# Layer-1 attention of a two-layer transformer kernel: block products on TensorE replaced by element-wise products on GpSimd and VectorE, with sums by ones-matrices

## The chip, the cores and the metric

The kernel runs on one core of a Trainium2 chip. The metric is the device time of one launch in microseconds (us). The kernel before took 2187.14, 2212.13 and 2214.79 us in three runs; the median is 2212.13 us.

## The reference

The input holds 16 sequence positions of 512 sequences with 128 features. Two layers follow each other; in each an attention and a feed-forward part read the same normalised input and are added to it. The part that is changed is the attention of layer 1: 16 heads of 8 features, over only 16 positions, with a relative term for keys and one for values.

```python
# T = 16 positions, B = 512 sequences, E = 128; H = 16 heads, d = 8
def _L1_attn_ref(query, in_proj_weight, in_proj_bias, rel_k_table, rel_v_table, out_w, out_b):
    qkv = einsum('tbe,fe->tbf', query, in_proj_weight) + in_proj_bias
    q, k, v = split(qkv, 3, axis=-1)
    q, k, v = (to_heads(q * d ** -0.5), to_heads(k), to_heads(v))   # (B * H, T, d)
    idx = clip(pos[None, :] - pos[:, None], -16, 16) + 16
    rel_k, rel_v = rel_k_table[idx], rel_v_table[idx]
    scores = einsum('nqd,nkd->nqk', q, k) + einsum('nqd,qkd->nqk', q, rel_k)
    probs = softmax(scores, axis=-1)
    attn = einsum('nqk,nkd->nqd', probs, v) + einsum('nqk,qkd->nqd', probs, rel_v)
    return einsum('tbe,fe->tbf', attn.transpose(1, 0, 2).reshape(T, B, E), out_w) + out_b

xn = layernorm(x);  x = x + L0_attn(xn) + L0_ffn(xn)      # L0_ffn: a gated recurrence over 16 steps
xn = layernorm(x);  x = x + L1_attn(xn) + L1_ffn(xn)      # L1_ffn: one of 8 experts for each token
```

## The kernel before

The program is a row of stages (one `nc.Block()` each); an engine enters the next stage when all have finished. Inside a stage each engine has its own list of instructions, written by hand, which it works off in order; semaphores make one wait for another. Batch b is one of the 16 positions with its 512 sequences, as 4 tiles (NST) of 128 partitions.

By the time of the profiled execution: projections and recurrence of layer 0 (0 to 290 us); attention of layer 0 (290 to 1022), whose value products go into four 32-column strips (L615); the output stage (1022 to 1147); routing and the projections of layer 1 (1147 to 1376); layer-1 attention with its start (to 1438), its main part (to 1900) and its output product (to 1935); the experts (to 2163); and gathering with the final sum (to 2251).

The output stage (L709 to L830) does, for each batch: the output product of layer 0 (`output`, L747, psB), sums on VectorE, the normalisation, four transpositions into psA (L758), a copy to XT on ScalarE (L787), a second copy in bf16 order (XB1, L789) and the router's products (L763, psR).

Routing and projections (L874 on) compute the experts' numbers and scatter the normalised tokens to `sorted_x` by 64 indirect DMAs on GpSimd (L1099). Queries, keys and relative terms are computed in 32 groups, split into three bf16 parts each and written to `q1_parts`, `k1_parts` and `r1_parts` in DRAM.

Layer-1 attention runs over 32 groups (4 quarters of the sequences times 8 pairs of heads) in a skewed loop, `skewed1`. A product multiplies 128 rows with 128 columns, 16 positions of 8 sequences each, and only the products of a sequence with itself are wanted, the diagonal blocks; 104 contracted rows hold the bf16 parts and a mask. Scores are computed once for their maxima (L1256, VectorE L1389) and once transposed (L1273) with the maxima as further rows, which SP writes into the stack by DMA (`put_maxima`, L1192). ScalarE takes exponentials (L1340) and splits them into two fp16 parts with GpSimd (L1345, L1234); TensorE multiplies them with the values (L1288), and a small product adds the relative values (L1301). `load` (L1178, L1183, L1186) fetches the stacks of the group three ahead. At the end the result is transposed, multiplied by `out_w`, and added to X (L1453), while GpSimd adds `out_b` (L1239).

The experts gather, multiply and write to `sorted_y`; the last stage gathers from there (L1623) and adds to X (L1548).

## Time and profile before

| | |
|---|---|
| median of three runs | 2212.13 us |
| profiled execution: its own time (its span, 48891 instructions; no other time of it is listed) | 2251.3 us |
| TensorE busy | 1538.2 us (68%) |
| VectorE busy | 1340.0 us (60%) |
| ScalarE busy | 969.4 us (43%) |
| GpSimd busy | 638.9 us (28%) |

The profiled execution is 39 us longer than the median. Its busy shares are means over stages with different limits, so they say little on the stage that is changed; a table by stage says more. In the profile's rows PE is TensorE, PEld its weight load, DVE VectorE, ACT ScalarE, POOL GpSimd, SP the queue of DMA issues; L12 is a line of the kernel; PEclk is the granted TensorE clock as a share of 2.4 GHz.

### The profile page before, as it was taken

To read this page: it belongs to the slowest core of one execution; us is meant where nothing else is said; L and a number is where in the kernel's file an instruction comes from. 1 tells how busy PE (TensorE), PEld (TensorE's weight loads), DVE (VectorE), ACT (ScalarE), POOL (GpSimd) and SP (SyncE) were. 2 spreads that over 40 slices of the span, in tenths; PEclk is the share of its full clock that TensorE was granted. 3 is DMA by queue.
4 is the path that set the end of the run, shared out by engine and by line. 5 is a ranking of instruction groups with operands and counts; after the bars stand their busy time and mean duration, and the time that the engine had idled before them with its cause. 6 is when DMAs were issued, how large, how long until landed. Compare 5 with 4: busy or idle time off the path is not lost. (4 is left out here: it accounts for less than half of the span.)

```text
span 2251.3 us, 48891 instructions
## 1 busy us (share of the span) xinstructions
PE 1538.2 (68%) x15966; PEld 1072.7 (48%) x15967; DVE 1340.0 (60%) x3035; ACT 969.4 (43%) x2015; POOL 638.9 (28%) x606
## 2 busy tenths in 40 slices
PE   5677646777777677775642472588988898688830
PEld 3333323333333333334532342588888898566620
DVE  5445456777677677765751476587777865344421
ACT  3334324555455455552221472365555655344310
POOL 2334300000000000003427202366656658000046
PEclk8878867898889889896555686698888968899975
DMA  5666742224223422310002355544444540311123
GB/s 173 170 182 166 191 123 71 54 54 99 59 54 65 94 54 54 73 40 7 0 24 86 127 205 136 90 78 77 82 74 82 88 74 8 96 45 47 45 60 103
DMA packets 124113, 191.77 MB, mean 85 GB/s; under 512 B 27728, under 2 KB 104272, under 8 KB 111568
## 3 DMA queue, kind: packets, MB, share of 16 engines
q1 hardware_dynamic: 119312, 176.83, 33.2%
q0 software_dynamic: 4096, 8.40, 1.3%
q10 hardware_dynamic: 576, 4.72, 0.5%
q8 instruction: 94, 1.54, 0.3%
q14 instruction: 35, 0.29, 0.0%
HBM read 99.43 MB, written 84.93 MB: 82 GB/s over the span
## 5 line engine op out<-in xcount | busy, mean ns | idle before, releaser
L658 DVE TENSOR_REDUCE NM<-psS 128x1 f32<-128x512 f32 (+3 forms) x1024 | 429.8, 472 | 185.7 <-PE psS L580 178.3
L635 ACT ACTIVATE BIG<-psST 128x512 f32<-128x512 f32 (+1 forms) x768 | 362.1, 523 | 374.4 <-PE psST L604 372.7
L1234 POOL TENSOR_TENSOR HX<-HX 128x512 f16<-128x512 f32 x256 | 301.7, 1182 | 208.2 <-ACT HX L1345 207.7
L571 PE MATMUL psS<-BIG 48*128 48x512 bf16 (+3 forms) x1024 | 164.7, 334 | 208.8 <-DMA BIG<-v_stack 98.6
L1340 ACT ACTIVATE HX<-psST 128x512 f32<-128x512 f32 x256 | 152.9, 597 | 245.6 <-PE psST L1273 244.3
L1389 DVE TENSOR_REDUCE NM<-psS 128x4 f32<-128x512 f32 x256 | 174.6, 684 | 120.7 <-PE psS L1256 119.9
L553 POOL TENSOR_TENSOR BIG<-BIG 128x128 f32<-128x128 f32 x64 | 26.1, 407 | 711.0 <-DVE BIG L676 711.0
L571 PEld LDWEIGHTS psS<-BIG 48*128 48x128 bf16 x1024 | 51.4, 97 | 340.5 <-DVE NM L658 205.2
L1288 PE MATMUL psO<-HX,VG 128*128 128x128 f16 x2048 | 181.8, 240 | 35.5 <-DVE HX L1398 34.5
L615 PE MATMUL psO<-BIG 128*32 128x512 f32 (+3 forms) x2048 | 191.0, 470 | 0.0
L1288 PEld LDWEIGHTS psO<-HX,VG 128*128 128x128 bf16 x2048 | 145.4, 109 | 42.9 <-DVE HX L1398 40.9
L1301 PE MATMUL psF<-RV,HX 128*128 128x18 f32 x1024 | 162.2, 286 | 1.0 <-DVE BIG L1444 1.0
L598 PE MATMUL psST<-BIG 50*128 50x512 bf16 (+3 forms) x1024 | 155.3, 324 | 10.7 <-DMA BIG<-NP 5.0
L1345 ACT CAST HX<-HX 128x512 f16<-128x512 f32 x256 | 156.2, 611 | 0.0
L1301 PEld LDWEIGHTS psF<-RV,HX 128*128 128x128 f32 x1024 | 155.0, 225 | 1.3 <-issue 1.1
L1256 PE MATMUL psS<-BIG 104*128 104x128 bf16 x1024 | 114.5, 244 | 56.7 <-DMA BIG<-r_parts 51.6
L1623 POOL DMA_INDIRECT HX<-sorted_y,pos x64 | 61.4, 960 | 264.7 <-DMA sorted_y<-BIG 245.5
L1273 PE MATMUL psST<-BIG 107*128 107x128 bf16 x1024 | 113.9, 241 | 16.8 <-DMA BIG<-NP 16.5
L1595 PE MATMUL psGU<-BIG 128*128 x288 | 105.4, 489 | 22.3 <-issue 19.1
L1256 PEld LDWEIGHTS psS<-BIG 104*128 104x128 bf16 x1024 | 88.5, 124 | 65.4 <-DMA BIG<-r_parts 46.4
L1533 DVE SCALAR_TENSOR_TENSOR BIG<-BIG,psGU 128x352 f32<-128x352 f32 x72 | 37.5, 521 | 132.2 <-ACT BIG L1564 132.2
L576 PE MATMUL psS<-BIG 64*128 64x128 bf16 x1024 | 113.7, 236 | 0.0
(176 smaller groups left out, 2983.9 us busy)
## 6 DMA issues: line engine op xcount, KB each, us to landing
v_stack<-OT_all SPq DMA_DIRECT2D x16, 1024.0 KB, 4.8
BIG<-v_stack SPq DMA_DIRECT2D x16, 1024.0 KB, 13.2
BIG<-q_stack SPq DMA_DIRECT2D x32, 384.0 KB, 5.9
BIG<-k_stack SPq DMA_DIRECT2D x32, 384.0 KB, 9.2
r_parts<-r SPq DMA_DIRECT2D x24, 512.0 KB, 3.6
BIG<-q_parts SPq DMA_DIRECT2D x192, 64.0 KB
BIG<-k_parts SPq DMA_DIRECT2D x192, 64.0 KB
BIG<-r_parts SPq DMA_DIRECT2D x32, 384.0 KB
```

The costliest lines, as they stand in the source:

```text
L571: nc.tensor.matmul(psS[:, (2 * u + ab) % 3, c0:c1], QS[r, s, 2 * g + hp, qb * P:(qb + 1) * P], KS[r, s, 2 * g + hp, 0:(qb + 1) * P], start ...
L598: nc.tensor.matmul(psST[:, (2 * v + ab) % 3, c0:c1], KS[r, s, 2 * g + hp, kb * P:(kb + 1) * P], QS[r, s, 2 * g + hp, q0:S], start=True, st ...
L615: ins = nc.tensor.matmul(psO[GW * h:GW * (h + 1), q0:S], VG[:, s, kb, HG * g + h, :], PR[:, (v - 1 + h // 2) % PRING, h % 2, c0:c1], start ...
L635: nc.scalar.activation(PR[:, v % PRING, ab, 0:w], psST[:, (2 * v + ab) % 3, 0:w], ACT.Exp)\
L658: ins = nc.vector.tensor_reduce(NM[:, g % 2, n:n + 1], psS[:, (2 * u + ab) % 3, c0:c0 + (qb + 1) * P], AX.X, ALU.max, negate=True)
L1234: nc.gpsimd.tensor_tensor(P21[:, v % RING, :], PR1[:, v % RING, :], P11[:, v % RING, :], ALU.subtract).then_inc(p21_done, 1)
L1256: ins = nc.tensor.matmul(psS1[:, u % 2, n * P:(n + 1) * P], QS1[0:MROW, g, h, k, :], KS1[0:MROW, g, h, k, :], start=True, stop=True)
L1288: ins = nc.tensor.matmul(psO1[:, v // 2 % 2, n * P:(n + 1) * P], VG1[:, g, k, 64 * h:64 * h + P], part[:, v % RING, n * P:(n + 1) * P], st ...
L1301: ins = nc.tensor.matmul(psF1[:, t, :], OS1[:, v // GU1 % 2, t].rearrange("p k s -> p (k s)"), RV1[:, t, :], start=True, stop=True)
L1340: nc.scalar.activation(PR1[:, v % RING, :], psST1[:, v % 2, :], ACT.Exp).then_inc(exp1_done, 1)
L1345: nc.scalar.copy(P11[:, v % RING, :], PR1[:, v % RING, :]).then_inc(p11_done, 1)
L1389: nc.vector.tensor_reduce(NM1[:, g % 2, h * NBT + 4 * c:h * NBT + 4 * c + 4], psS1[:, u % 2, :].rearrange("p (k s) -> p k s", k=4), AX.X, ...
```

## The change

Queries, keys and values of layer 1 are computed in the output stage: for each batch three fp32 products of 512 columns from XT (psQKV), evacuated with their bias on ScalarE and stored to `qkv1` in DRAM, features on partitions. The split parts, the stacks and the copy XB1 go.

Routing and attention share one stage. Attention runs over 16 chunks n (quarter of the sequences bq, group g of 4 heads = 32 features); a chunk's partitions are 4 blocks c of 4 keys times 32 features, so that each partition holds one feature of the keys 4c to 4c + 3. For each of 4 query blocks q the elements are 4 queries t, 4 keys s and 128 sequences:

- ScalarE, `shifted_keys`: key plus its relative term (a bias that hangs on key minus query), one instruction for each of 7 diagonals, into KP (a ring of three).
- GpSimd: query times KP into PRD.
- TensorE, `scores`: a matrix of ones (ONEQ) sums over the 8 features of a head, into four column strips of psS1.
- VectorE, `maxima`; TensorE subtracts them by a product with `ident`; ScalarE takes the exponential into PP.
- TensorE sums over the keys (DENM); VectorE takes reciprocals and normalises PP.
- TensorE, `spread`: four products on strips of 32 rows bring each probability to the partitions of its head's features, into psPB.
- VectorE, `values`: value plus relative term, times psPB, again by 7 diagonals.
- TensorE, `sums`: ONEV sums over the key blocks into four column strips; ScalarE copies them to AT.

After each fourth chunk the output product (64 products of 32 rows) writes into psPB and VectorE adds it to X. SP loads keys and queries two chunks ahead behind the products of the chunk (`load_qk`), the values behind its `values` (`load_v`). The scattering DMAs stand behind the products of each chunk on GpSimd. `out_b` is added by VectorE where the experts' result is copied.

```diff
...
+qkv1 = nc.dram_tensor("qkv1", [3, NST, P, B, P], F32, kind="Internal").ap()
...
+        for b in range(B):
+            for n in range(3):
+                sp.wait_ge(qkv_sb, b * 3 + n + 1)
+                sp.dma_start(qkv1[n, :, :, b, :].rearrange("q h x -> h q x"),
+                             QKV[:, b % 2, n, :].rearrange("p (q x) -> p q x", q=NST)).then_inc(qkv_out[b % 2], 16)
...
+            for n in range(3):
+                nc.tensor.matmul(psQKV[:, n, :], WP[:, n, :], XT[:, s, :], start=True, stop=True).then_inc(qkv_ps, 1)
...
+            for n in range(3):
+                act.wait_ge(qkv_ps, b * 3 + n + 1)
+                nc.scalar.activation(QKV[:, s, n, :], psQKV[:, n, :], ACT.Identity,
+                                     bias=b1[:, n:n + 1]).then_inc(qkv_sb, 1)
...
+def diagonals():
+    for m in range(-3, 4):
+        t0 = max(0, -m)
+        yield m, t0, t0 + m, 4 - abs(m)
...
+        def load_qk(n):
+            bq, g, s = n // NG, n % NG, n % 2
+            for c in range(4):
+                sp.dma_start(KG[32 * c:32 * c + 32, s], qkv1[1, bq, 32 * g:32 * g + 32, 4 * c:4 * c + 4, :])\
+                  .then_inc(qk1_in[s], 16)
+            for c in range(4):
+                sp.dma_start(QR[32 * c:32 * c + 32, s], qkv1[0, bq, 32 * g:32 * g + 32, :, :]).then_inc(qk1_in[s], 16)
+        def load_v(n):
+            bq, g, s = n // NG, n % NG, n % 2
+            for c in range(4):
+                sp.dma_start(VS1[32 * c:32 * c + 32, s], qkv1[2, bq, 32 * g:32 * g + 32, 4 * c:4 * c + 4, :])\
+                  .then_inc(v1_in[s], 16)
...
+        for c in range(4):
+            sp.dma_start(RKC[32 * c:32 * c + 32, :], a["relk"][0:32, 4 * c + 1:4 * c + 1 + NM1]).then_inc(g_in, 16)
+        load_qk(0)
...
+        for c in range(4):
+            for h in range(HG):
+                at = 32 * c + HD * h
+                sp.dma_start(RVC[at:at + HD, :], a["relv"][4 * c + 1:4 * c + 1 + NM1, :].rearrange("m e -> e m"), allow_slow_non_contiguous=True)\
+                  .then_inc(g_in, 16)
+        load_qk(1)
+        load_v(0)
+        for t in range(4):
+            for g in range(NG):
+                sp.dma_start(WO1[32 * t:32 * t + 32, g, :], a["out_w"][32 * g:32 * g + 32, :]).then_inc(g_in, 16)
...
+        load_v(1)
+        for n in range(NCH):
+            if n + 2 < NCH:
+                sp.wait_ge(prod_done, 4 * n + 4)
+                load_qk(n + 2)
+                sp.wait_ge(pv1_done, 4 * n + 4)
+                load_v(n + 2)
...
+        for n in range(NCH):
+            for q in range(4):
+                k = 4 * n + q
+                if q == 0:
+                    pool.wait_ge(qk1_in[n % 2], 128 * (n // 2 + 1))
+                pool.wait_ge(kp_ready, k + 1)
+                if k >= 3:
+                    pool.wait_ge(qk1_done, k - 2)
+                nc.gpsimd.tensor_tensor(PRD[:, k % 3], QR[:, n % 2, 4 * q:4 * q + 4].unsqueeze(2).to_broadcast([P, 4, 4, P]),
+                                        KP[:, k % 3], ALU.mult).then_inc(prod_done, 1)
...
+            for j in range(4 * n, 4 * n + 4):
+                pool.indirect_dma_start(sorted_x, bass.IndirectOffsetOnAxis(pos[:, j:j + 1], 0),
+                                        HX[:, j // NST, j % NST, :], None).then_inc(scattered, 16)
...
+        def shifted_keys(n, q):
+            if n >= NCH:
+                return
+            k = 4 * n + q
+            if q == 0:
+                act.wait_ge(qk1_in[n % 2], 128 * (n // 2 + 1))
+            if k >= 3:
+                act.wait_ge(prod_done, k - 2)
...
+            for m, t0, s0, w in diagonals():
+                at = 4 * t0 + s0
+                col = m - 4 * q + 15
+                ins = nc.scalar.activation(flat_kp[:, at:at + 5 * (w - 1) + 1:5, :], KG[:, n % 2, s0:s0 + w, :],
+                                           ACT.Identity, bias=RKC[:, col:col + 1])
+            ins.then_inc(kp_ready, 1)
...
+        for n in range(NCH + 2):
+            shifted_keys(n + 1, 2)
+            if n >= 2:
+                act.wait_ge(sum_done, 4 * (n - 2) + 4)
+                if (n - 2) % NG == 0 and n - 2:
+                    act.wait_ge(y1_ps, (n - 2) // NG)
+                nc.scalar.copy(AT[:, (n - 2) % NG], psO1[:, :, :]).then_inc(at_done, 1)
+            if n < NCH:
+                act.wait_ge(sub_done, n + 1)
+                if n >= 2:
+                    act.wait_ge(pb_done, 4 * (n - 2) + 4)
+                nc.scalar.activation(PP[:, n % 2].rearrange("p a s x -> p (a s x)"),
+                                     psS1[:, :, :].rearrange("p a x -> p (a x)"), ACT.Exp, scale=SCALE).then_inc(exp1_done, 1)
+            shifted_keys(n + 1, 3)
+            shifted_keys(n + 2, 0)
+            shifted_keys(n + 2, 1)
...
+        def maxima(n):
+            dve.wait_ge(qk1_done, 4 * n + 4)
+            chain(nc.vector.tensor_reduce(M1, psS1[:, :, :].rearrange("p a (s x) -> p a x s", s=4), AX.X, ALU.max))
+            chain(nc.vector.transpose(T1.rearrange("p a x -> p (a x)"), M1.rearrange("p a x -> p (a x)")))
+            chain(nc.vector.tensor_reduce(M2, T1.rearrange("p a (y c h) -> p (a y) h c", c=4, h=HG), AX.X, ALU.max,
+                                          negate=True))
+            chain(nc.vector.tensor_copy(BC, M2.unsqueeze(2).to_broadcast([P, 16, 4, HG])))
+            if n:
+                dve.wait_ge(sub_done, n)
+            nc.vector.transpose(M3.rearrange("p a x -> p (a x)"), BC.rearrange("p y c h -> p (y c h)"))\
+                .then_inc(negmax_ready, 1)
+        def values(n, q):
+            k = 4 * n + q
+            if q == 0:
+                dve.wait_ge(v1_in[n % 2], 64 * (n // 2 + 1))
+            dve.wait_ge(pb_done, k + 1)
+            if k >= 2:
+                dve.wait_ge(sum_done, k - 1)
...
+            for m, t0, s0, w in diagonals():
+                at, col = 4 * t0 + s0, m - 4 * q + 15
+                ins = nc.vector.scalar_tensor_tensor(flat_p2[:, at:at + 5 * (w - 1) + 1:5, :], VS1[:, n % 2, s0:s0 + w, :],
+                                                     RVC[:, col:col + 1], flat_pb[:, at:at + 5 * (w - 1) + 1:5, :],
+                                                     ALU.add, ALU.mult)
+            ins.then_inc(pv1_done, 1)
+        for n in range(NCH + 3):
+            if n < NCH:
+                maxima(n)
+            if 1 <= n <= NCH:
+                values(n - 1, 0)
+                values(n - 1, 1)
+            if n < NCH:
+                dve.wait_ge(den_done, n + 1)
+                chain(nc.vector.reciprocal(psD1, psD1))
+            if tail(n):
+                bq = n // NG - 1
+                dve.wait_ge(y1_ps, bq + 1)
...
+                nc.vector.tensor_tensor(x, psPB[:, :, :].rearrange("p t (q d) -> p t q d", q=4), x, ALU.add).then_inc(x2_done, 1)
+            if 1 <= n <= NCH:
+                values(n - 1, 2)
+            if n < NCH:
+                nc.vector.tensor_tensor(PP[:, n % 2], PP[:, n % 2], psD1.unsqueeze(2).to_broadcast([P, 2, 4, P]),
+                                        ALU.mult).then_inc(pn_ready, 1)
+            if 1 <= n <= NCH:
+                values(n - 1, 3)
...
+        def scores(n, q):
+            if n >= NCH:
+                return
+            k = 4 * n + q
+            pe.wait_ge(prod_done, k + 1)
+            if q == 0 and n:
+                pe.wait_ge(exp1_done, n)
+            for t in range(4):
+                ins = nc.tensor.matmul(psS1[32 * t:32 * t + 32, q // 2, :], ONEQ[:, q % 2, :],
+                                       PRD[:, k % 3, t].rearrange("p s x -> p (s x)"), start=(q % 2 == 0), stop=(q % 2 == 1))
+            ins.then_inc(qk1_done, 1)
+        def spread(n, q):
+            k = 4 * n + q
+            if q == 0:
+                pe.wait_ge(pn_ready, n + 1)
+            if k:
+                pe.wait_ge(pv1_done, k)
+            for t in range(4):
+                r = slice(32 * t, 32 * t + 32)
+                ins = nc.tensor.matmul(psPB[:, t, :], BS1[r, q % 2, :], PP[r, n % 2, q // 2].rearrange("p s x -> p (s x)"),
+                                       start=True, stop=True)
+            ins.then_inc(pb_done, 1)
+        def sums(n, q):
+            k = 4 * n + q
+            pe.wait_ge(pv1_done, k + 1)
+            if q == 0 and n:
+                pe.wait_ge(at_done, n)
+            for s in range(4):
+                for t in range(4):
+                    ins = nc.tensor.matmul(psO1[32 * t:32 * t + 32, q, :], ONEV, PR2[:, k % 2, t, s, :],
+                                           start=(s == 0), stop=(s == 3))
+            ins.then_inc(sum_done, 1)
...
+        for n in range(NCH + 3):
+            if n < NCH:
+                pe.wait_ge(negmax_ready, n + 1)
+                for half in range(2):
+                    ins = nc.tensor.matmul(psS1[:, half, :], ident[:, :], M3[:, half, :].unsqueeze(1).to_broadcast([P, 4, P]),
+                                           start=False, stop=True, skip_group_check=True)
+                ins.then_inc(sub_done, 1)
+            if 1 <= n <= NCH:
+                spread(n - 1, 1)
+            if n < NCH:
+                pe.wait_ge(exp1_done, n + 1)
+                if n:
+                    pe.wait_ge(pn_ready, n)
+                for s in range(4):
+                    ins = nc.tensor.matmul(psD1, DENM, PP[:, n % 2, :, s, :], start=(s == 0), stop=(s == 3))
+                ins.then_inc(den_done, 1)
+            if 1 <= n <= NCH:
+                sums(n - 1, 0)
+            if tail(n):
+                pe.wait_ge(at_done, n - 1)
+                if n <= NCH:
+                    pe.wait_ge(pv1_done, 4 * (n - 1) + 2)
+                for q in range(4):
+                    for g in range(NG):
+                        for t in range(4):
+                            r = slice(32 * t, 32 * t + 32)
+                            ins = nc.tensor.matmul(psPB[:, t, q * P:(q + 1) * P], AT[r, g, q, :], WO1[r, g, :],
+                                                   start=(g == 0), stop=(g == NG - 1))
+                ins.then_inc(y1_ps, 1)
+                if n <= NCH:
+                    pe.wait_ge(x2_done, n // NG)
+            if 1 <= n <= NCH:
+                spread(n - 1, 2)
+            scores(n + 1, 0)
+            if 1 <= n <= NCH:
+                sums(n - 1, 1)
+            scores(n + 1, 1)
+            if 1 <= n <= NCH:
+                spread(n - 1, 3)
+                sums(n - 1, 2)
+            scores(n + 1, 2)
+            scores(n + 1, 3)
+            if n < NCH:
+                spread(n, 0)
+            if 1 <= n <= NCH:
+                sums(n - 1, 3)
```

On SP, in the main loop of layer-1 attention, one turn before: three DMAs write the maxima of a group, thirteen load the stacks three groups ahead.

```order
L1192 DMA BIG<-NP 1x32x128 [waits n1_split]
L1192 DMA BIG<-NP 1x32x128 x2
L1178 DMA BIG<-q_parts 8x4096 [waits exp1_done]
L1178 DMA BIG<-q_parts 8x4096 x5
L1183 DMA BIG<-k_parts 8x4096 x6
L1186 DMA BIG<-r_parts 48x4096
```

The same queue in the changed kernel, one turn from `load_v(n + 2)` (L923) to `load_qk(n + 3)` (L915 keys, L918 queries).

```order
L923 DMA BIG<-qkv 32x512 [waits pv1_done]
L923 DMA BIG<-qkv 32x512 x3
L915 DMA BIG<-qkv 32x512 [waits prod_done]
L915 DMA BIG<-qkv 32x512 x3
L918 DMA BIG<-qkv 32x2048 x4
```

The keys and queries of a chunk now stand in the queue behind the values of the chunk before, whose wait is for VectorE.

On ScalarE in the main loop before, exponential (L1340) and split (L1345) alternate.

```order
L1340 ACTIVATE HX<-psST 128x512 [waits p21_done,st1_done]
L1343 REGISTER_ALU
L1345 CAST HX<-HX 128x512 [waits pv1_done,exp1_done]
L1340 ACTIVATE HX<-psST 128x512 [waits p21_done,st1_done]
L1343 REGISTER_ALU
```

On ScalarE in the changed kernel: the copy into AT (L1004), the exponential of a chunk (L1009), then shifted keys (L988) of the next two chunks.

```order
L1004 COPY r<-psO 128x512 [waits sum_done]
L1009 ACTIVATE BIG<-psS 128x1024 [waits pb_done,sub_done]
L988 ACTIVATE BIG<-BIG,r 128x128 [waits prod_done]
L988 ACTIVATE BIG<-BIG,r 128x2x128
L988 ACTIVATE BIG<-BIG,r 128x3x128
L988 ACTIVATE BIG<-BIG,r 128x4x128
L988 ACTIVATE BIG<-BIG,r 128x3x128
L988 ACTIVATE BIG<-BIG,r 128x2x128
L988 ACTIVATE BIG<-BIG,r 128x128
L988 ACTIVATE BIG<-BIG,r 128x128 [waits prod_done,qk1_in0]
```

An exponential stands behind the shifted keys of later chunks, of which the first waits for its chunk's loads (qk1_in0).

On TensorE in the main loop before: value products (L1288) and scores (L1256) of two groups; transposed scores (L1273) follow.

```order
L1288 MATMUL psO<-HX,VG 128x128 [waits p21_done,o1_evac]
L1288 MATMUL psO<-HX,VG 128x128 x7
L1254 REGISTER_ALU
L1256 MATMUL psS<-BIG 128x128 [waits max1_done]
L1256 MATMUL psS<-BIG 128x128 x3
L1271 REGISTER_ALU
```

On TensorE in the changed kernel, the head of a chunk's step: subtraction (L1177), `spread` (L1148), denominators (L1187), `sums` (L1159), `scores` (L1136).

```order
L1177 MATMUL psS<-r,ident 128x512 [waits negmax_ready]
L1177 MATMUL psS<-r,ident 128x512
L1148 MATMUL psPB<-BIG,r 128x512 [waits pv1_done]
L1148 MATMUL psPB<-BIG,r 128x512 x3
L1187 MATMUL psD<-BIG,r 128x256 [waits pn_ready,exp1_done]
L1187 MATMUL psD<-BIG,r 128x256 x3
L1159 MATMUL psO<-BIG,r 32x128 [waits at_done,pv1_done]
L1159 MATMUL psO<-BIG,r 32x128 x15
L1148 MATMUL psPB<-BIG,r 128x512 [waits pv1_done]
L1148 MATMUL psPB<-BIG,r 128x512 x3
L1136 MATMUL psS<-BIG,r 32x512 [waits exp1_done,prod_done]
L1136 MATMUL psS<-BIG,r 32x512 x3
```

The sets of four products with their waits on VectorE (pv1_done) and ScalarE (exp1_done) take the place of the blocks.

## Rows read from the trace of the kernel before

**Rows 1.** Windows by stage: from:to, length, busy PE, PEld, DVE, ACT, POOL, PEclk, DMA share, GB/s.
```profile
0.00:290.00 290.00, 189.72 (x578) 99.82 (x579) 137.32 (x288) 96.01 (x174) 101.62 (x88) 0.83 0.67 181
...
1022.00:1147.00 125.00, 80.05 (x328) 69.04 (x328) 82.99 (x257) 31.36 (x64) 51.99 (x48) 0.52 0.01 2
1147.00:1376.00 229.00, 104.64 (x452) 72.95 (x452) 108.00 (x229) 97.32 (x178) 64.74 (x65) 0.69 0.36 131
1376.00:1438.00 62.00, 18.69 (x165) 14.25 (x166) 32.01 (x47) 7.29 (x15) 17.53 (x10) 0.52 0.51 86
1438.00:1900.00 462.00, 407.17 (x4958) 392.22 (x4956) 350.71 (x665) 273.94 (x499) 298.00 (x254) 0.85 0.43 74
1900.00:1935.00 35.00, 30.73 (x224) 30.16 (x224) 12.17 (x19) 17.67 (x32) 17.54 (x15) 0.81 0.03 6
```

**Rows 2.** Timeline of TensorE, output stage: start, length, instruction, [wait before it].
```profile
1101.46 1.11 PE L758 MATMUL psA<-ident,BIG 128*128 128x128 f32 x4 [1.53 <-DVE BIG L101]
1103.25 1.88 PE L763 MATMUL psR<-rw,BIG 128*128 128x8 f32 x8 [0.68 <-ACT BIG L787]
1104.98 2.05 PE L747 MATMUL psB<-WC,OT_all 128*128 128x128 f32 x8
...
1108.68 0.69 PE L758 MATMUL psA<-ident,BIG 128*128 128x128 f32 x2 [1.65 <-DVE BIG L101]
```

**Rows 3.** Timeline of TensorE: gate products of layer 0, value products in four strips.
```profile
36.92 2.74 PE L438 MATMUL psG<-BIG 128*128 128x512 f32 x6
...
804.39 1.07 PE L615 MATMUL psO<-BIG 128*32 128x512 f32 x8
```

**Rows 4.** Groups of ScalarE: count | busy, mean ns | idle before, releaser.
```profile
L298 ACT ACTIVATE BIG<-BIG 128x128 f32<-128x128 f32 x3 | 0.7, 294 | 0.0
...
L789 ACT COPY BIG<-BIG 128x512 f32 (+1 forms) x16 | 9.9, 618 | 2.6 <-ACT BIG L787 1.7
...
L1340 ACT ACTIVATE HX<-psST 128x512 f32<-128x512 f32 x256 | 152.9, 597 | 245.6 <-PE psST L1273 244.3
```

**Rows 5.** Groups of VectorE, and sixteen of one form in its timeline.
```profile
L1038 DVE TENSOR_TENSOR BIG<-psC,r 128x128 f32 x64 | 13.2, 282 | 24.5 <-remote 24.5
...
L1453 DVE TENSOR_TENSOR X<-psO,X 128x512 f32 x16 | 11.1, 692 | 14.2 <-PE psO L1319 14.2
...
1355.56 3.25 DVE L1038 TENSOR_TENSOR BIG<-psC,r 128x128 f32 x16
...
L676 DVE RECIPROCAL BIG<-BIG 128x16 f32<-128x16 f32 x64 | 14.8, 232 | 0.1
...
L1442 DVE RECIPROCAL RI<-psF 128x32 f32<-128x32 f32 x32 | 11.0, 343 | 8.1 <-PE psF L1301 8.1
...
L1389 DVE TENSOR_REDUCE NM<-psS 128x4 f32<-128x512 f32 x256 | 174.6, 684 | 120.7 <-PE psS L1256 119.9
```

**Rows 6.** Groups of GpSimd, and two scattering DMAs in its timeline.
```profile
L553 POOL TENSOR_TENSOR BIG<-BIG 128x128 f32<-128x128 f32 x64 | 26.1, 407 | 711.0 <-DVE BIG L676 711.0
...
L1239 POOL TENSOR_TENSOR X<-X,bout_row 128x512 f32 x16 | 19.7, 1283 | 0.0
...
1197.18 0.96 POOL L1099 DMA_INDIRECT sorted_x<-HX,pos  x1 [0.30 <-issue]
1198.44 0.95 POOL L1099 DMA_INDIRECT sorted_x<-HX,pos  x1 [0.30 <-issue]
```

**Rows 7.** SP's issues in the timeline; DMA group: count, KB each, issue to landing.
```profile
1450.48 2.33 SPq L1178 DMA_DIRECT2D BIG<-q_parts  x6
1399.66 15.76 SPq L1202 DMA_DIRECT2D RV<-in_relv  x32
...
X<-in_x SPq DMA_DIRECT2D x16, 256.0 KB, 4.7
```

**Rows 8.** Instructions of two VectorE lines: minimum/median/maximum ns, first and last start.
```profile
L1411 DVE SCALAR_TENSOR_TENSOR NR<-psN,NP x32: 278/278/279, 1417.1 to 1878.1; 32x128 f32<-32x128 f32 x32
...
L1417 DVE TENSOR_TENSOR NP<-NR,NP x32: 278/1258/1262, 1418.2 to 1879.3; 32x128 bf16<-32x128 f32 x32
```

More of the change, by code:

```diff
@@ L779, in _ @@
                 output(0, 0)
-                def body(b, s, last):
-                    if not last:
+                for b in range(B):
+                    s = b % 2
+                    if b < B - 1:
                         output(b + 1, 1 - s)
@@ new lines, in _ @@
+                for q in range(4):
+                    shifted_keys(0, q)
+                    if q == 1:
+                        act.wait_ge(bs_ps, 1)
+                        nc.scalar.copy(BS1, psTR[:, 0:2, :]).then_inc(d_const, 1)
+                for q in range(2):
+                    shifted_keys(1, q)
+                for n in range(NCH + 2):
[14 more added lines that the diff above has]
+                    shifted_keys(n + 2, 1)
@@ L1046, in _ @@
             @block.tensor
             def _(pe):
+                pe.wait_ge(d_const, 1)
+                for half in range(2):
+                    ins = nc.tensor.transpose(psTR[:, half, :], NAT[:, half, :], ident[:, :])
+                ins.then_inc(bs_ps, 1)
+                def scores(n, q):
[9 more added lines that the diff above has]
+                    ins.then_inc(qk1_done, 1)
@@ L1048, in _ @@
+                for q in range(2):
+                    scores(0, q)
                 pe.wait_ge(e_const, 80)
@@ L1143, in program @@
-        ost1_ready, o1T_ps, o1T_sb, y1_ps, x2_done = (sem(n) for n in (
-            "ost1_ready", "o1T_ps", "o1T_sb", "y1_ps", "x2_done"))
-        GU1, NU1, STEPS1 = 8, 32, NG1 // 4
-        L_T, L_S, L_V, L_E, L_F, L_N = 2, 16, 20, 22, 31, 37
-        MROW = 104
-        def skewed1(eng, body):
-            for u in range(NU1):
-                body(0, u, lambda lag, u=u: u - lag >= 0)
-            with eng.Fori(1, STEPS1) as i:
-                for u in range(NU1):
-                    body(i, u, lambda lag: True)
-            for u in range(L_N - GU1 + 1):
-                body(STEPS1, u, lambda lag, u=u: u - lag < 0 and lag > 0)
```

588 lines of the change are left out of this document (84 added, 504 removed).

## Prediction

> **What bounds the kernel now.** I read the table by stage first, then the rows of the stages that the change touches. The change replaces everything between 1147 and 1935 us: the stage with routing and projections (229 us), the start-up of layer-1 attention (62), its main part (462) and the output product (35), together 788 us [rows 1]. In the main part TensorE is busy 407 of 462 us at a granted clock of 0.85, with VectorE at 351, GpSimd at 298 and ScalarE at 274. TensorE bounds it, since it multiplies 128x128 blocks of which only the diagonal is wanted. The stage ahead (1022 to 1147 us, "the output stage" below) is also touched: there the clock is at its lower level of 1.2 GHz (0.52), and TensorE is busy 80 of 125 us. 2% of the median, 44 us, is about what can be told from no change. The profiled execution (2251.3 us) is 39 us above the median of the runs; I make the sum against it and carry the difference over to the median.
>
> **Removed:** the 788 us.
>
> **Added in the output stage.** Each of 16 batches gets three 512-column fp32 products. Three such took 2.74 us at 2.4 GHz [rows 3], so some 5.3 us at 1.2 GHz. A batch takes 7.2 us from one transposition to the next; its products take 1.11, 1.88 and 2.05 us there [rows 2], with 0.7 us in which TensorE waits for the copied transposition. At 1.2 GHz that gives 11.0 us per batch, 3.8 us more than now, or 61 us in all; at 2.4 GHz everything fits into 7.2 us and nothing is added. Stage one (first row of [rows 1]), with a like mix at 65% busy, got 0.83. I take 15 us, plus 3 us for the last stores, 18 us; bounds 3 and 64. ScalarE's three evacuations replace one copy there and it is busy only 31 of 125 us, so they hide.
>
> **Added: the new attention, 16 chunks.** Prices first.
> ScalarE: 294 ns for 128 and 618 ns for 512 elements [rows 4], so 0.186 us per instruction plus 0.84 ns per element. A group of shifted keys (7 instructions, 2048 elements) costs 1.3 + 1.7 = 3.0 us; the exponential of 1024 elements 0.60 + 512 x 0.00084 = 1.0 us; the copy into AT 0.6 us.
> VectorE with one operand in PSUM: 282 ns for 128, 692 ns for 512 [rows 5], so 0.145 us plus 1.07 ns per element. A group of `values` (7 instructions, 2048 elements) costs 1.0 + 2.2 = 3.2 us alone; 16 back to back took 3.25 us instead of 16 x 0.282, which would make it 2.7. I take 3.0. Reciprocals: 232 ns for 16 and 343 for 32 elements, 6.9 ns each, so 256 cost 1.9 us. The normalisation of 1024 elements costs 1.2 us. `maxima`: 1.2 us for the reduction of 1024 (684 for 512), four ops of 256 at about 0.42 us, and their waits on each other, 3.3 us. One chunk is 3.3 + 4 x 3.0 + 1.9 + 1.2 = 18.4 us of VectorE.
> GpSimd: 407 ns for 128, 1283 for 512 [rows 6], 2.28 ns per element: a product of 2048 costs 4.8 us (as four single ops of 512 it would be 5.1). The scattering DMAs start 1.26 us apart. One chunk is 4 x 4.8 + 4 x 1.26 = 24.2 us.
> TensorE at 2.4 GHz: a 512-column fp32 product takes 0.91 us. Four products into four 32-column strips took 1.07 us together (eight records, one set) [rows 3], so strips run side by side; `scores`, `spread` and `sums` are four such sets each. One chunk: 12 x 0.9, plus 1.8 for the subtraction and 1.9 for the denominators, 14.5 us; 29 us at 1.2 GHz.
>
> None of these sums sets the period; a loop of waits does. SP issues `load_qk(n+3)` only behind `load_v(n+2)`, which waits until the last `values` group of chunk n is done. From that end: four plus eight DMAs are issued at 0.39 to 0.49 us each [rows 7], 5.4 us, and the last, of 256 KB, lands 4.7 us later: 10.1 us. ScalarE, whose queue is in order, holds three groups of shifted keys of that chunk ahead of the exponential of the chunk before: 9.0 us, then the copy (0.6) and the exponential (1.0). TensorE's denominators wait for it (1.9), VectorE's reciprocal for those (1.9), then come `values` 2 (3.0), the normalisation (1.2) and `values` 3 (3.0), whose end lets SP go on. Sum: 10.1 + 9.0 + 0.6 + 1.0 + 1.9 + 1.9 + 3.0 + 1.2 + 3.0 = 31.7 us per chunk. `spread` 2 hides behind the reciprocal and `spread` 3 behind the normalisation at 2.4 GHz; at 1.2 GHz the denominators add 1.9 and the two spreads some 4.8 (queued sums and scores ahead of them are doubled too), so 38.4. The stage with 104.6 of 229 us busy got 0.69 and the old attention 0.85: about half the time at the upper level, so I take 35 us.
>
> Around it: SP issues 63 DMAs before the last constant is in, 28 us, and it lands 4.7 us later; 16 of them read the value table element by element, which no row prices (I bound it by 0 and 20 us): 40 us. Then keys and four products of chunk 0 (3.0 + 19.2), four scattering DMAs (5.1) that wait some 5 us for the routing, four products of chunk 1 (19.2) and its step on VectorE (20): 71 us. Thirteen periods follow, 13 x 35 = 455. The last two steps need no load: 21 us and four `values` groups with their spreads, 15.5; the last output product and sum, 9. The output products of the three earlier quarters stand between `sums` 0 and `spread` 2 with VectorE's sum (2.3 us) behind them: 6 us each, 18. Sum: 40 + 71 + 455 + 45 + 18 = 629 us.
>
> The last stage gains an addition in place of a copy (283 ns either way by the 282 ns above): nothing. Its start needs the scattering done; the last four DMAs stand behind the last product, 40 us ahead of the end.
>
> Balance: 629 - 788 + 18 = -141 us. On the span 2110, on the median **2071 us**; I say 2070.
>
> **Rivals.**
> (a) *The loads are not late, GpSimd sets the pace.* If data land fast enough, or the wait comes earlier than I think, the period is GpSimd's 24.2, say 25 us: 174 + 325 = 499, balance -271, 1941 us. The order of the DMAs speaks against it, the single prices for it.
> (b) *GpSimd slows VectorE.* A VectorE op with two SBUF inputs went from 278 to 1258 ns in the median while GpSimd multiplied; one with a PSUM and an SBUF input stayed at 278 to 279 in all 32 [rows 8]. `values` has one tensor in SBUF, one in PSUM and a scalar column, so I expect no loss; should the column make it a case of the first kind, it goes at GpSimd's pace, 1.0 + 2048 x 0.00228 = 5.7 us a group. Two groups are in the loop: 40.4 us per chunk, 16 us more around it, balance -55, 2157 us. The Trainium skill ("GPSIMD Engine Reference", section 8, Key points) names this contention for ops in a two-port mode or with two SBUF inputs; by that rule `values` is spared, and the two rows agree.
> (c) *The lower clock throughout.* Period 38.4, output stage +64, 10 us more around: 174 + 10 + 499 - 788 + 64 = -41, 2171 us. For it: the output stage runs at 0.52 although TensorE is busy 64% there, and the new attention would be at 45%.
> (d) *Slower: the small tiles do not run side by side.* Column strips are shown, four row strips of 32 rows (`spread`, the output product) are not, nor strips of 128 columns with so many weight loads (`sums`). If none overlapped, the 12 sets would cost 3.6 us each, with the rest 47 us of TensorE per chunk at the upper clock, about 52 with the waits, and 30 more around: 174 + 30 + 676 - 788 + 18 = +110, 2322 us. It decides from a period of (788 - 18 - 174) / 13 = 46 us. The Trainium skill ("TensorEngine Tiling (Array Packing)", Key Properties) says that tiles work independently and in parallel, row tiles too; no row of this trace shows that for 32-row tiles.
>
> **How the numbers follow.** Forecast 0.42, (a) 0.15, (b) 0.08, (c) 0.18, (d) 0.12; 0.05 is left for what I don't see, such as a product on GpSimd that costs twice its row. The forecast's own span runs from 31.7 us per chunk and +3 in the output stage (2013) to 38 and +30 (2122). The range 1940 to 2185 takes in (a), (b) and (c) and leaves out (d). Faster by over 2% (below 2168): nearly all of the forecast, (a), two thirds of (b), four tenths of (c), 0.70; within 2%: 0.15; slower: (d) and half of the rest, 0.15.
>
> **What would show it.** In the profile of the changed kernel: ScalarE idle before the second group of shifted keys of a step, released by the DMA from `qkv1`; VectorE idle before the reciprocal, released by TensorE's denominators, by about 9 us a chunk; GpSimd idle about 10 us of 35; a chunk period near 35 us; a start of some 40 us before the first shifted keys. If instead GpSimd has no idle time, (a) holds; if `values` instructions of 512 elements take over 1 us, (b); if a set of four small products takes 3 us or more, (d). I would be wrong most likely in the landing time and in the clock.

## The result, and the profile after

The changed kernel took 2131.85 us (median of 4 runs, 2128.53 to 2134.16) against 2213.46 us before (the three runs given above and a fourth of 2220.97); the ratio is 0.9694 (95% interval 0.9624 to 0.9764). The ratio counts fast runs alone and is not the quotient of the two medians, which is 0.963. The kernel is faster, and inside the stated range, but 62 us above the forecast of 2070: by the medians the gain is 82 us, 57% of the 143 us forecast; by the ratio it is 3.1%, where 6.5% was forecast. The profiled execution spans 2130.8 us, close to the median.

The table by stage of the changed kernel (columns as in [rows 1]): output stage; start of the attention stage without work; chunks 0 and 1 up to the first turn of the loop; thirteen turns; the last two chunks; experts.

```profile
1022.00:1160.00 138.00, 104.66 (x444) 66.11 (x436) 83.59 (x260) 53.79 (x97) 52.40 (x49) 0.83 0.32 92
1160.00:1194.00 34.00, 0.00 (x0) 0.00 (x0) 0.00 (x0) 0.00 (x0) 0.00 (x0) 0.56 0.55 121
1194.00:1286.00 92.00, 41.77 (x254) 14.50 (x254) 66.42 (x95) 39.25 (x87) 65.12 (x22) 0.64 0.08 22
1286.00:1763.00 477.00, 248.86 (x3036) 127.31 (x3036) 242.32 (x459) 175.73 (x390) 284.36 (x105) 0.78 0.20 51
1763.00:1815.00 52.00, 32.76 (x492) 20.17 (x492) 32.87 (x65) 2.78 (x4) 2.65 (x3) 0.81 0.07 18
1815.00:2042.00 227.00, 187.67 (x1008) 135.10 (x1008) 89.50 (x215) 83.75 (x288) 0.00 (x0) 0.95 0.20 59
```

No engine is busy for more than 60% of the thirteen turns (GpSimd, 284 of 477 us). So waits set their length. TensorE's timeline in the output stage, against [rows 2]: the same products take about half as long, since the clock is now at 0.83 and no longer at 0.52, and the three new products (L783) fill the gap.

```profile
1103.55 0.60 PE L772 MATMUL psA<-ident,BIG 128*128 128x128 f32 x4
1104.83 1.06 PE L777 MATMUL psR<-rw,BIG 128*128 128x8 f32 x8 [0.67 <-ACT BIG L804]
1105.74 2.82 PE L783 MATMUL psQKV<-BIG,WP 128*128 128x512 f32 x6
1108.40 1.05 PE L761 MATMUL psB<-WC,OT_all 128*128 128x128 f32 x8
```

The longest waits of the attention stage:

```profile
ACT BIG L988 <- DMA BIG<-qkv: 300.0, 13, 29.3
DVE psD L1107 <- PE psD L1187: 199.9, 14, 15.4
```

Thirteen waits of ScalarE for the loads, one in each turn, come to 300 us, and VectorE waits for the denominators, 14 us a chunk where the forecast had about 9. One turn on ScalarE, and the issues on SP of a turn:

```profile
1366.21 9.13 ACT L988 ACTIVATE BIG<-BIG,r 128x128 f32<-128x128 f32 x21 [21.71 <-DMA BIG<-qkv]
1375.24 0.56 ACT L1004 COPY r<-psO 128x512 f32<-128x512 f32 x1
1375.71 1.02 ACT L1009 ACTIVATE BIG<-psS 128x1024 f32<-128x1024 f32 x1
...
1401.64 9.12 ACT L988 ACTIVATE BIG<-BIG,r 128x128 f32<-128x128 f32 x21 [21.91 <-DMA BIG<-qkv]
1410.67 0.56 ACT L1004 COPY r<-psO 128x512 f32<-128x512 f32 x1
1411.13 1.02 ACT L1009 ACTIVATE BIG<-psS 128x1024 f32<-128x1024 f32 x1
```

```profile
1391.15 1.70 SPq L923 DMA_DIRECT2D BIG<-qkv  x4
1392.90 1.81 SPq L915 DMA_DIRECT2D BIG<-qkv  x4
1394.75 2.00 SPq L918 DMA_DIRECT2D BIG<-qkv  x4
```

The exponentials are 35.4 us apart. SP starts at 1391.15 us, with the end of `values` 3; ScalarE starts its three groups at 1401.64, 10.5 us later (10.1 in the forecast's loop), and they take 9.1 us (9.0). Four groups of the changed kernel, against [rows 4], [rows 5] and [rows 6]:

```profile
L963 POOL TENSOR_TENSOR BIG<-BIG 128x2048 f32<-128x2048 f32 x64 | 289.6, 4546 | 236.1 <-issue 141.5
L988 ACT ACTIVATE BIG<-BIG,r 128x128 f32<-128x128 f32 (+3 forms) x448 | 196.2, 526 | 342.7 <-DMA BIG<-qkv 300.0
...
L1094 DVE SCALAR_TENSOR_TENSOR BIG<-BIG,r,psPB 128x128 f32<-128x128 f32 (+3 forms) x448 | 197.7, 513 | 42.8 <-PE psPB L1148 39.6
...
L1107 DVE RECIPROCAL psD<-psD 128x256 f32<-128x256 f32 x16 | 28.3, 1766 | 199.9 <-PE psD L1187 199.9
```

GpSimd's product takes 4.55 us (4.8 forecast), seven `values` 3.6 us by their mean of 513 ns, 3.1 back to back (3.0), the reciprocal 1.8 (1.9). A set of four `spread` products took 1.14 to 1.18 us in the same turn: strips of 32 rows do overlap.

One thing stands in the timelines of VectorE and GpSimd that the forecast doesn't have. In the start, in chunk 1, VectorE's copy of 256 elements into BC (in `maxima`) took 14.11 us instead of 0.29, until GpSimd was through with three products in a row:

```profile
1253.56 14.11 DVE L1077 COPY r<-r 128x256 f32<-128x256 f32 x1
1254.12 13.39 POOL L963 TENSOR_TENSOR BIG<-BIG 128x2048 f32<-128x2048 f32 x3
1267.70 0.45 DVE L1080 STREAM_TRANSPOSE r<-r 128x256 f32<-128x256 f32 x1
```

In the later turns GpSimd stands still when this copy comes, since it waits for the same loads; its median there is 294 ns.

### The profile page after: what moved, and what is told of

It reads as the page before. It is cut to its first block and busy times, and to the rows that moved or that the text cites. A ratio compares the mean times of both kernels' runs of the same rounds, so it can differ in the third digit from the quotient of the medians.

```text
span 2130.8 us, 40386 instructions
## 1 busy us (share of the span) xinstructions
PE 1323.5 (62%) x14048; PEld 723.5 (34%) x14049; DVE 1177.6 (55%) x2693; ACT 813.3 (38%) x1807; POOL 592.6 (28%) x392
## 5 line engine op out<-in xcount | busy, mean ns | idle before, releaser
L963 POOL TENSOR_TENSOR BIG<-BIG 128x2048 f32<-128x2048 f32 x64 | 289.6, 4546 | 236.1 <-issue 141.5
L988 ACT ACTIVATE BIG<-BIG,r 128x128 f32<-128x128 f32 (+3 forms) x448 | 196.2, 526 | 342.7 <-DMA BIG<-qkv 300.0
L1094 DVE SCALAR_TENSOR_TENSOR BIG<-BIG,r,psPB 128x128 f32<-128x128 f32 (+3 forms) x448 | 197.7, 513 | 42.8 <-PE psPB L1148 39.6
L1187 PE MATMUL psD<-BIG,r 128*128 128x256 f32 x128 | 55.8, 612 | 184.9 <-ACT BIG L1009 184.9
L1187 PEld LDWEIGHTS psD<-BIG,r 128*128 128x128 f32 x128 | 38.1, 312 | 207.0 <-ACT BIG L1009 198.4
L603 PEld LDWEIGHTS psST<-BIG 64*128 64x128 bf16 x2048 | 97.0, 101 | 32.6 <-issue 11.9
L603 PE MATMUL psST<-BIG 64*128 64x64 bf16 x2048 | 107.5, 197 | 0.0
L1148 PE MATMUL psPB<-BIG,r 32*128 32x512 f32 x512 | 78.1, 681 | 46.6 <-DVE BIG L1094 39.1
L579 PE MATMUL psS<-BIG 64*128 64x64 bf16 x1024 | 100.1, 201 | 0.0
L403 POOL TENSOR_TENSOR OT_all<-BIG,OT_all 128x512 bf16<-128x512 f32 x32 | 42.3, 1341 | 138.9 <-ACT OT_all L329 138.9
```

The lines of the kernel that those rows point to most:

```text
L603: ins = nc.tensor.matmul(psST[:, (2 * v + ab) % 3, c0 + 64 * half:c0 + 64 * half + 64], EM[r, 2 + half, :], EM[r, 0, 0:64], start=False, s ...
L963: nc.gpsimd.tensor_tensor(PRD[:, k % 3], QR[:, n % 2, 4 * q:4 * q + 4].unsqueeze(2).to_broadcast([P, 4, 4, P]), KP[:, k % 3], ALU.mult).th ...
L988: ins = nc.scalar.activation(flat_kp[:, at:at + 5 * (w - 1) + 1:5, :], KG[:, n % 2, s0:s0 + w, :], ACT.Identity, bias=RKC[:, col:col + 1])
L1094: ins = nc.vector.scalar_tensor_tensor(flat_p2[:, at:at + 5 * (w - 1) + 1:5, :], VS1[:, n % 2, s0:s0 + w, :], RVC[:, col:col + 1], flat_pb ...
```

## The experiments

Two questions were open: why the forecast came out too low, and whether the loop of late loads is what sets the 35 us. Theory 1 is that loop. Theory 2 adds that the wait for the loads hides another, the copy that GpSimd holds up. The ratios below are to the kernel before, run on the same chip. Differences in us between two variants are of medians, some of them from different chips; where it matters, lengths within the profiled executions stand beside them.

### The kernel before, run again

Nothing is edited; before_look2 and before_look3 are two more executions for the same question.

> The kernel before, unchanged, once more. It asks where the 39 us went by which its profiled execution (2251 us) lay above its median (2213), whereas the changed kernel's profiled span (2131) lies on its own. Theory A, the clock: the profiled execution of before got less of the upper TensorE clock than the timed runs in the stages that TensorE bounds; then this execution lies between 2187 and 2225 us, and by stage the difference sits with a higher granted clock in routing and projections (0.69 then) and in the main part of layer-1 attention (0.85 then), while its stages with VectorE or DMA ahead keep their length. Theory B, profiling lengthens the kernel with more instructions: then this execution is again near 2250 us, spread over all stages.

Measured: 2174.52 us. Theory B is wrong, since this profiled execution is shorter than every timed run beside it (2186.84 and more), and theory A holds only in part: the stages that the change leaves took 1461 us here and 1463 in the first execution, so the difference lies in the stages that it removes, but there the clock explains only some of it. The four stages (routing and projections; start; main part; output product) in this execution:

```profile
1146.00:1315.00 169.00, 99.68 (x452) 69.09 (x452) 107.94 (x229) 96.65 (x178) 68.66 (x66) 0.76 0.51 177
1315.00:1377.00 62.00, 18.58 (x166) 13.45 (x166) 32.27 (x48) 7.79 (x15) 17.61 (x11) 0.54 0.50 86
1377.00:1823.00 446.00, 391.52 (x4951) 374.75 (x4952) 354.49 (x662) 273.67 (x497) 297.74 (x252) 0.89 0.44 76
1823.00:1858.00 35.00, 29.99 (x229) 29.33 (x228) 13.02 (x21) 17.67 (x32) 18.59 (x16) 0.85 0.03 8
```

712 us against 788 in [rows 1]. 60 of the 76 us are in routing and projections at the same work: there the first execution has gaps on TensorE, VectorE and ScalarE, up to 50 us long, while GpSimd goes on scattering every 1.26 us. Some of them end without a releaser on the core, for instance on ScalarE and VectorE:

```profile
1243.70 0.58 ACT L950 CAST r<-psC 128x512 bf16<-128x512 f32 x1 [50.10 <-remote]
...
1244.18 0.62 ACT L919 CAST BIG<-BIG 128x512 bf16<-128x512 f32 x1
1244.31 0.69 DVE L1029 TENSOR_TENSOR BIG<-psC,r 128x512 f32<-128x512 f32 x1 [22.11 <-issue]
```

> The kernel before, unchanged, a third look. Routing and projections took 229 us in the first profiled execution and 169 us in the second, the main part of layer-1 attention 462 and 446 us. If the 60 us are a stall that single executions have, this stage is near 169 us here, or again near 229 with gaps of 8 to 50 us that end without a releaser on the core; if the length of the stage is spread evenly, it lies between.

> The kernel before, unchanged, a fourth look, with the same two outcomes.

Measured: 2197.35 and 2224.02 us. Routing and projections took 169.6 and 168.5 us; the 60 us were in one execution of four. The length of the main part goes with the granted clock. From before_look2 and then before_look3:

```profile
1378.00:1842.00 464.00, 406.27 (x4951) 390.44 (x4951) 346.41 (x661) 273.47 (x497) 297.08 (x252) 0.86 0.43 73
```

```profile
1383.00:1871.00 488.00, 439.33 (x4928) 427.46 (x4926) 339.35 (x658) 271.98 (x495) 293.23 (x250) 0.78 0.41 69
```

It is 446 us at 0.89, 464 at 0.86, 488 at 0.78. So the removed stages are worth 712, 731 and 755 us in three executions, and 788 only where the stall is. What is left of each span is 1461, 1465 and 1467 us, and 1463 in the first: the executions differ in what the change removes, and hardly elsewhere.

Next, the kernel before without its 64 scattering DMAs:

```diff
-                for b in range(B):
-                    for st in range(NST):
-                        j = b * NST + st
-                        pool.indirect_dma_start(sorted_x, bass.IndirectOffsetOnAxis(pos[:, j:j + 1], 0),
-                                                HX[:, b, st, :], None).then_inc(scattered, 16)
-                pool.wait_ge(scattered, 16 * NTILE)
```

> The kernel before without its 64 scattering DMAs (sorted_x is not written, the experts work on what it held). In the profiled execution of 2251 us the gaps lay at 1195 to 1244 us, while GpSimd scattered. If the scattering causes them, its runs lie near 2170 us or below, and closer together than those of before (37 us apart); if they come from something else, the runs are spread as before.

Measured: 2199.44 us (2193.13 to 2218.51), ratio 1.002 (0.9985 to 1.0054). The scattering doesn't set the time or the spread of the runs (25 us over ten runs here, 27 over thirteen of before). What released the gaps of the one execution stays open.

### SP's order, and the copy's form

The loads of values are issued one turn later (sp_swap):

```diff
                     if n + 2 < NCH:
                         sp.wait_ge(prod_done, 4 * n + 4)
                         load_qk(n + 2)
-                        sp.wait_ge(pv1_done, 4 * n + 4)
-                        load_v(n + 2)
+                    if 1 <= n <= NCH - 2:
+                        sp.wait_ge(pv1_done, 4 * n)
+                        load_v(n + 1)
```

> SP issues the values of a chunk (load_v) one turn later, behind the next load_qk, so that loads of keys and queries no longer stand behind a wait for VectorE. Theory 1, the loop of late loads alone sets the 35 us: without it the period falls to GpSimd's own 4 x 4.55 + 4 x 1.26 = 23.2 us plus waits, some 25 us (the one step without a load took 20.6 us from exponential to exponential), the kernel by 13 x 10 = 130 us, to 2000 us. Theory 2, the wait for the loads hides a second one: VectorE's copy into BC (L1077) took 14.1 us instead of 0.29 while GpSimd multiplied three products in a row; with the loads early GpSimd always multiplies while the maxima are worked out, the copy sticks in every chunk, the period becomes 20.6 + 13.8 = 34 us, and the kernel stays within 20 us of 2132.

Measured: 2076.16 us (2057.56 to 2100.05), ratio 0.9475 (0.9392 to 0.9559): 56 us less than the changed kernel, between the theories. The group of the copy, and three copies in VectorE's timeline, two of them with the products of GpSimd that follow:

```profile
L1078 DVE COPY r<-r 128x256 f32<-128x256 f32 x16 | 128.1, 8009 | 0.6
```

```profile
1426.06 13.73 DVE L1078 COPY r<-r 128x256 f32<-128x256 f32 x1
...
1460.75 0.29 DVE L1078 COPY r<-r 128x256 f32<-128x256 f32 x1
...
1461.49 13.55 POOL L964 TENSOR_TENSOR BIG<-BIG 128x2048 f32<-128x2048 f32 x3
...
1556.40 14.12 DVE L1078 COPY r<-r 128x256 f32<-128x256 f32 x1
...
1556.96 13.41 POOL L964 TENSOR_TENSOR BIG<-BIG 128x2048 f32<-128x2048 f32 x3
```

The copy takes some 14 us in nine chunks of sixteen and 0.3 us in the others. In all nine it begins while the last scattering DMA of a chunk runs, 0.17 to 0.57 us ahead of GpSimd's products, and ends behind the third of them; where it begins 0.74 us ahead (at 1460.75) or more, it goes through. Where it sticks, exponentials are 34 us apart (1265.80, 1299.74, 1333.78), as theory 2 has it; from 1460 to 1533 us it goes through, and they come every 22.7 us (1463.60, 1486.27, 1509.01), as theory 1 has it. The loop has two gaits. That a different share of them makes the wide spread of the runs fits, but isn't shown: one execution was profiled.

The copy is written as a reduction over an axis of one element (bc_reduce, on the changed kernel):

```diff
-chain(nc.vector.tensor_copy(BC, M2.unsqueeze(2).to_broadcast([P, 16, 4, HG])))
+chain(nc.vector.tensor_reduce(BC, M2.unsqueeze(2).unsqueeze(4).to_broadcast([P, 16, 4, HG, 1]), AX.X, ALU.max))
```

> The copy into BC is written as a reduction over an axis of one element; reductions from SBUF kept 0.69 us while GpSimd multiplied. The loads stay as they are. Both theories: the one stuck copy in the start goes (-13.8 us), the period stays at 35 us: 2118 us. Theory 1 alone would have the copy's form make no other difference; if the period falls as well, the copy was in the loop already, against both.

Measured: 2114.04 us (ratio 0.961, 0.9548 to 0.9672), 18 us less; exponentials still some 35 us apart (1318.68, 1354.45, 1389.90). In the profiled executions the start, from SP's first issue to the second exponential, took 94.9 us instead of 109.3; the other 4 us lie where nothing was edited. The reduction in the place where the copy stuck, with GpSimd's products 0.56 us behind its beginning (at 1245.40):

```profile
1244.84 0.42 DVE L1077 TENSOR_REDUCE r<-r 128x256 f32<-128x256 f32 x1
```

Both edits together (both):

> Both edits. Theory 1: as sp_swap with 14 us off at the start, some 1985 us. Theory 2: only here does the period fall, from 35 to about 25 us, and the kernel to 1980 to 1995 us, whereas sp_swap alone gains little. Rival: GpSimd's products also slow other VectorE work (values with its scalar column, the normalisation): then values takes over 0.6 us per instruction on the mean (0.51 now) and the period stays above 30 us.

Measured: 1949.02 us, ratio 0.8856 (0.8797 to 0.8915). Exponentials are 22.8 us apart (1323.62, 1346.44). The rival falls: `values` take 513 ns on the mean, as before. Singly the edits give 56 and 18 us, together 183. The copy as a reduction takes 0.42 us in all sixteen chunks, and GpSimd is now busy 304 of 334 us (a stretch of fourteen turns, columns as in [rows 1]):

```profile
1256.00:1590.00 334.00, 256.97 (x3245) 122.00 (x3248) 261.78 (x493) 188.22 (x400) 304.12 (x112) 0.93 0.26 71
```

### The terms of the loop, one at a time

On bc_reduce, ScalarE takes the exponential ahead of the third group of shifted keys (exp_first):

```diff
         for n in range(NCH + 2):
-            shifted_keys(n + 1, 2)
             if n >= 2:
                 ...
             if n < NCH:
                 ...
+            shifted_keys(n + 1, 2)
             shifted_keys(n + 1, 3)
```

> On bc_reduce (2114 us; period 35 us), with the loads still behind the wait for values. ScalarE copies AT and takes the exponential of a chunk ahead of the third group of shifted keys of the next chunk. The loop as predicted holds three groups (9.0 us) between the loads and the exponential; with two it is 3.0 us shorter: period 32, the kernel 13 x 3.0 = 40 us faster, 2075 us. If the exponential is not in the loop (the loads and GpSimd's products alone set it), nothing changes: 2114 us.

Measured: 2075.98 us (2071.22 to 2079.26), ratio 0.9426 (0.9354 to 0.9499): 38 us less. Two groups now stand between the loads and the exponential, and the exponentials are 32.3 us apart; from the second to the fifteenth it is 439.7 us, in bc_reduce 479.8:

```profile
1445.54 6.12 ACT L988 ACTIVATE BIG<-BIG,r 128x128 f32<-128x128 f32 x14 [18.33 <-DMA BIG<-qkv]
1451.57 0.56 ACT L1003 COPY r<-psO 128x512 f32<-128x512 f32 x1
1452.03 1.02 ACT L1008 ACTIVATE BIG<-psS 128x1024 f32<-128x1024 f32 x1
```

Also on bc_reduce, the loads of keys in halves (keys_halved; the counts that are waited for rise with them):

```diff
         for c in range(4):
-            sp.dma_start(KG[32 * c:32 * c + 32, s], qkv1[1, bq, 32 * g:32 * g + 32, 4 * c:4 * c + 4, :])\
...
+            for j in (0, 2):
+                sp.dma_start(KG[32 * c:32 * c + 32, s, j:j + 2], qkv1[1, bq, 32 * g:32 * g + 32, 4 * c + j:4 * c + j + 2, :])\
...
```

> On bc_reduce. The four loads of keys become eight of half the size: the same bytes, four issues of 0.45 us more between the end of values and the landing of the queries. The loop as predicted: +1.8 us a chunk, +24 us in all, 2138 us. If the period is set by bytes, or by GpSimd's or VectorE's work, it stays at 2114 us.

Measured: 2146.22 us (2144.64 to 2152.9), ratio 0.975 (0.9677 to 0.9824): 32 us more. The issues of keys take 3.68 us instead of 1.81:

```profile
1314.11 3.68 SPq L916 DMA_DIRECT2D BIG<-qkv  x8
1317.84 1.80 SPq L919 DMA_DIRECT2D BIG<-qkv  x4
```

From the second exponential to the fifteenth it is 507.1 us against 479.8 in bc_reduce, 2.1 us a turn (1.8 expected). The second comes 12 us later, but 10 of these lie ahead of the stage, which the edit doesn't touch: its first issue comes at 1164.70 us instead of 1154.70. So the edit is worth some 29 of the 32 us, and the issues are in the loop.

### What bounds the better version, and its start

On both, the 64 scattering DMAs behind the products are left out, with the wait for their end:

> On both (1949 us; period 22.9 us). The 64 scattering DMAs are left out, so sorted_x is not written and the experts work on what it held. If GpSimd sets the pace of both (4 x 4.55 us of products and 4 x 1.26 us of scattering), the period falls until the loop over exponential, denominators, values and maxima is reached, 20.6 us as in the step without a load: 13 x 2.3 = 30 us, some 9 us of the wait for the routing and 5 us of the first four DMAs go too, 1905 us. If VectorE's loop is the bound already, only the 14 us at the start go: 1935 us.

Measured: 1915.22 us, ratio 0.8699 (0.8633 to 0.8765). Exponentials are 19.7 us apart (1296.12, 1315.85, 1335.56) where they were 22.8, and from the second to the fifteenth it is 274.3 us instead of 308.2: GpSimd did set the pace, and the loop behind it is a little shorter than I took it. These 34 us are the whole gain. The 14 us expected at the start didn't come; the wait for the routing (`pos_ready`) was left in the kernel, and GpSimd still waits 8.9 us for it:

```profile
L964 POOL TENSOR_TENSOR BIG<-BIG 128x2048 f32<-128x2048 f32 x64 | 291.1, 4578 | 102.8 <-PE psS L1133 50.1 <-ACT BIG L985 43.9 <-DVE pos L1058 8.9
```

Also on both, the waits at the start (both_early):

```diff
             for c in range(4):
-                sp.dma_start(RKC[32 * c:32 * c + 32, :], a["relk"][0:32, 4 * c + 1:4 * c + 1 + NM1]).then_inc(g_in, 16)
+                sp.dma_start(RKC[32 * c:32 * c + 32, :], a["relk"][0:32, 4 * c + 1:4 * c + 1 + NM1]).then_inc(rk_in, 16)
+            sp.dma_start(sel, a["sel"]).then_inc(rk_in, 16)
...
-            sp.dma_start(sel, a["sel"]).then_inc(g_in, 16)
...
-            act.wait_ge(g_in, 16 * (4 + 1 + 16 + 16 + 1))
+            act.wait_ge(rk_in, 16 * 5)
...
-            dve.wait_ge(g_in, 16 * (4 + 1 + 16 + 16 + 1))
+            dve.wait_ge(rk_in, 16 * 5)
...
+                if k == 0:
+                    dve.wait_ge(g_in, 16 * (16 + 16 + 1))
```

> On both. ScalarE and VectorE wait only for the relative keys and the matrix sel (five DMAs, issued first) and not for the 33 DMAs of the value table, the output weights and the bias, for which VectorE waits ahead of its first values. The start of the stage, 34 us until the first shifted keys, falls to the landing of the first loads, some 12 us: -22 us, 1927 us. If the routing on VectorE is the longer chain there (its two-operand ops take 4.2 to 4.9 us instead of 0.7 while GpSimd multiplies), less: 1935 to 1945 us.

Measured: 1930.0 us (1923.62 to 1935.93), ratio 0.8779 (0.8711 to 0.8847), the fastest that does all the work, some 202 us below the changed kernel. ScalarE starts 13.87 us after its last work of the stage before, released by the loads from `qkv1` (34.0 us in both):

```profile
1164.13 6.12 ACT L989 ACTIVATE BIG<-BIG,r 128x128 f32<-128x128 f32 x14 [13.87 <-DMA BIG<-qkv]
```

## Why the prediction was wrong, by its own steps

**The sum itself** came close, 21 us too low. On the profiled spans:

| term | forecast, us | measured, us |
|---|---|---|
| stages that stay (2251.3 - 788; 2130.8 - 13 - 655) | 1463 | 1463 |
| output stage | +18 beside 125 | +13 |
| constants | 40 | 34 |
| chunks 0 and 1 | 71 | 92 |
| thirteen periods and three output products | 455 + 18 = 473 | 477 |
| last two steps | 45 | 52 |
| sum | 2110 | 2131 |

**The step that failed** is "The profiled execution (2251.3 us) is 39 us above the median of the runs; I make the sum against it and carry the difference over to the median". By it the 2110 us became 2071; these 39 us and the 21 of the sum make up the miss. But the excess lay in what is removed: a stall of 60 us in routing and projections, which three other executions don't have, and a main part whose length goes with the clock (446 to 488 us). A kernel without these stages has no such excess to give back, and its profiled span (2130.8) lies on its median (2131.85). Against a typical execution of before (2195.5 us, removed stages 731) the same terms give 2195.5 - 731 + 647 = 2112, with nothing to carry. The 788 us of "Removed" were by 33 to 76 us too many. The sign stood in the trace that the forecast was made from (ScalarE's wait of 50.10 us with no releaser on the core); what caused the stall stays open.

**The second miss** is a mis-sized term, "71 us" for chunks 0 and 1, which took 92. The stuck copy accounts for 13.8 of the 21 us (the start of bc_reduce is 14.4 us shorter). Three operations of the routing with two SBUF inputs took 4.8, 4.9 and 4.2 us beside GpSimd's products, where the like take 0.69 in a quiet stretch, so the routing came later, and GpSimd's first scattering waited 9.1 us for it instead of 5:

```profile
1197.81 4.79 DVE L1034 TENSOR_TENSOR r<-LOG,r 128x512 f32<-128x512 f32 x1
...
1221.48 0.69 DVE L1056 TENSOR_TENSOR r<-r 128x512 f32<-128x512 f32 x1
...
1225.93 1.45 POOL L968 DMA_INDIRECT sorted_x<-HX,pos  x1 [9.11 <-DVE pos L1061]
```

Rival (b) had this mechanism, but I weighed it for `values` alone. There it doesn't act (513 ns; 513 with GpSimd busy 304 of 334 us too). I did not weigh the copy in `maxima`, which counts as one of "four ops of 256 at about 0.42 us". The Trainium skill ("SBUF — State Buffer", Who interferes with whom) says that copies can take the port pair that VectorE shares with GpSimd and that a reduction doesn't; the runs agree (14.1 us as a copy, 0.42 as a reduction). It also says that whichever instruction issues first has the pair for its whole length; the trace differs, and here it decides: the copy's record begins 0.56 us ahead of the products, and the copy ends behind the third of them (13.4 us), not behind one (4.55). Why it waits for all three isn't shown.

**Right:** the loop of waits. The period without the output product was 34.1 to 35.7 us (35 taken, 31.7 to 38.4 as bounds). What stood between the lower bound and the 35.4 us of the turn shown above was for the most part what the forecast named: the denominators took 3.78 us instead of 1.9, at the lower clock (0.50 from 1376.7 to 1380.6 us) after TensorE had waited 14.67 us, and `spread` 2 didn't hide (1.3 us).

```profile
1376.78 3.78 PE L1187 MATMUL psD<-BIG,r 128*128 128x256 f32 x8 [14.67 <-ACT BIG L1009]
```

Each term that was moved alone answered: three groups to two, -38 us (-40 expected); four issues more, +32, of which 29 by the edit (+24); the loads taken out of the loop, and the period falls to GpSimd's 22.8 (23.2 to 25 expected) once the copy is out of the way. So rival (a) is false for this kernel and true behind its two waits. Rival (d) is false: a set takes 1.1 to 1.2 us. Rival (c) is false in the output stage, where the clock rose to 0.83; in the loop it was 0.78, and the period lay midway between the forecast's bounds for the two clocks.

**What holds the changed kernel back** from the 1949 us of both edits is the order of SP's queue and, behind it, the copy.

## What to carry to other kernels

Before you carry the excess of a profiled execution over the median to the forecast, find the stage in which it sits; if the change removes that stage, the excess goes with it, and the stages that stay plus the new terms are the forecast. A wait that ends last can hide another of nearly its size: here each repair alone gave 56 and 18 us and both gave 183, so look at what the freed engine will collide with. In one in-order DMA queue, a load that is needed early should not stand behind one that waits for the end of the step.
